# A gated-FFN kernel: second T matrix in 32-row blocks turned by VectorE, and the first batch's h brought to rows through DRAM

**Trace summary.** The page is one execution under the profiler, slowest core; times in us unless marked ns, Lnnn a source line. Parts: engine busy times, 40 slices in busy tenths (PEclk is TensorE's granted clock), DMA queues, the critical chain, the costliest instruction groups (busy, mean ns, idle before and its releaser), DMA issues.

```text
span 297.5 us, 6195 instructions
## 1 busy us (share of the span) xinstructions
PE 293.3 (99%) x2192; PEld 281.1 (94%) x2192; DVE 224.1 (75%) x433; ACT 175.1 (59%) x291; POOL 20.1 (7%) x38
## 2 busy tenths in 40 slices
PE   8999999999999999999999999999999999999996
PEld 7999989999899989999899998999989999899995
DVE  2899878995778947698478985699756996678745
ACT  4688636872487524974348834587346772487532
POOL 0004310000100001000110001100020000200010
PEclk9999999999999999999999999999999999999999
DMA  5998767763525443352633535244361552210001
GB/s 164 306 360 215 184 192 211 227 206 82 130 63 185 140 142 70 106 186 98 161 83 113 169 98 149 71 141 143 103 172 40 149 199 63 86 35 0 3 0 37
DMA packets 49456, 39.30 MB, mean 132 GB/s; under 512 B 17700, under 2 KB 41124, under 8 KB 49444
## 3 DMA queue, kind: packets, MB, share of 16 engines
q1 hardware_dynamic: 48772, 38.29, 43.3%
q0 software_dynamic: 256, 0.52, 0.8%
q10 hardware_dynamic: 416, 0.33, 0.4%
HBM read 34.93 MB, written 3.93 MB: 131 GB/s over the span
## 4 chain that ended last, share of the span: by engine, by line
PE 96%; DVE 1%; issue 1%; ACT 0%; POOL 0%; POOLq 0%; ACTq 0%; DVEq 0%
PE up_gate L794 31%; PE up_lin L794 31%; PE down L809 9%; PE down L810 5%; PE spare L809 4%; PE front L809 4%; PE front L757 3%; PE front L810 2%; PE spare L810 2%; PE up_lin L847 1%; PE down L871 0%; PE down L807 0%; PE down L806 0%; DVE net_sum L712 0%; DVE out_sb L726 0%
## 5 line engine op out<-in xcount | busy, mean ns | idle before, releaser
L794 PE MATMUL up_gate<-hT_split,wi_split 128*128 128x256 f32 x768 | 102.9, 283 | 0.2 <-ACT hT_split L556 0.2
L794 PE MATMUL up_lin<-hT_split,wi_split 128*128 128x256 f32 x768 | 102.6, 283 | 0.0
L794 PEld LDWEIGHTS up_gate<-hT_split,wi_split 128*128 128x128 f32 x768 | 96.8, 192 | 0.8 <-issue 0.4
L794 PEld LDWEIGHTS up_lin<-hT_split,wi_split 128*128 128x128 f32 x768 | 96.8, 192 | 0.0
L651 DVE TENSOR_TENSOR prod<-up_lin,prod 128x512 f32<-128x512 f32 x64 | 44.0, 688 | 29.1 <-PE up_lin L794 21.1
L512 ACT ACTIVATE prod<-up_gate 128x512 f32<-128x512 f32 x64 | 38.2, 597 | 43.8 <-PE up_gate L794 29.6
L500 ACT CAST prod_split<-prod 128x512 fp32r<-128x512 f32 x64 | 39.2, 613 | 9.6 <-DVE prod L651 9.6
L636 DVE TENSOR_TENSOR prod_split<-prod,prod_split 128x512 fp32r<-128x512 f32 x64 | 43.7, 682 | 0.7
L809 PE MATMUL down<-wo_split,prod_split 128*128 128x512 f32 x120 | 42.8, 399 | 0.0
L622 DVE TENSOR_TENSOR wi_split<-raw,wi_split 128x1024 fp32r<-128x1024 f32 x32 | 38.8, 1214 | 1.3 <-ACT wi_split L479 1.2
L810 PE MATMUL down<-wo_split,prod_split 128*128 128x256 f32 x128 | 36.0, 281 | 0.0
(11 more groups left out here) (86 smaller groups left out, 266.4 us busy)
## 6 DMA issues: line engine op xcount, KB each, us to landing
raw<-in_L_cond_Wi_dram SPq DMA_DIRECT2D x32, 512.0 KB, 4.2
raw<-in_L_cond_Wo_dram SPq DMA_DIRECT2D x16, 512.0 KB, 4.2
raw<-in_L_cond_sWi_dram SPq DMA_DIRECT2D x8, 256.0 KB, 6.1
out_dram<-out_sb SPq DMA_DIRECT2D x16, 128.0 KB, 1.7
x_sb<-in_x_dram SPq DMA_DIRECT2D x7, 256.0 KB, 2.9
h_spill<-h_blocks SPq DMA_DIRECT2D x28, 64.0 KB, 1.8
hT_blocks<-h_spill SPq DMA_DIRECT2D x7, 256.0 KB, 2.8
T_blocks<-in_L_cond_T_dram SPq DMA_DIRECT2D x48, 32.0 KB, 2.5
```

Of the source, the lines that this page charges most:

```text
L794: last = nc.tensor.matmul(bank[:, j, :], wi_split[m][:, net, l, c, f * P:(f + 1) * P], hT_split[:, r, c, :], start=i == 0, stop=i == len(t ...
```

**Old kernel.**

| what | value |
|---|---|
| time, median of 3 runs | 300.0 us (299.31 to 300.25) |
| the profiled execution's own time | 299.43 us |
| its span | 297.5 us |
| granted TensorE clock, mean | 1.00 of full speed |
| TensorE busy (matmul) | 293.3 us, 99% |
| VectorE busy | 224.1 us, 75% |
| ScalarE busy | 175.1 us, 59% |
| GpSimd busy | 20.1 us, 7% |
| bytes moved | 39.30 MB, mean 132 GB/s |
| share of TensorE in the chain that ended last | 96% |

**Computes.**

```python
# x: (8, 256, 256); T: (100, 256, 256); Wi0, Wi1: (5, 256, 1024); Wo: (5, 1024, 256)
h = x + einsum('bij,bjk->bik', T[itok_B_1_98 - 1], x)

def gated_ffn(v, wi0, wi1, wo):
    return (gelu(v @ wi0) * (v @ wi1)) @ wo

share  = gated_ffn(h, sWi0, sWi1, sWo)
expert = gated_ffn(h, Wi0[label], Wi1[label], Wo[label])       # label = itok_B_0_2
gate_in = concatenate([expert[:, 0], share[:, 0]], axis=-1)
w = softmax(relu(gate_in @ g0) @ g1)
out = h + expert * w[:, 0] + share * w[:, 1]
```

**Modification.** For batch 1, T is no longer loaded whole into `T_sb` by one transfer of 256 KB and turned by four TensorE transposes into PSUM. It is loaded like the later ones, in eight transfers of 32 KB into `T_blocks`, issued between the shared and the expert Wo pieces, and turned by VectorE in the first batch after the product of tile 4. The first batch's h, turned in blocks, went to `h_keep` in sixteen transfers of 16 KB from SBUF to SBUF; it now goes to DRAM in four transfers, and from there to `h_keep` in four more, issued after the first two weight pieces of batch 2's set are issued. VectorE's `turn_h(1)` waits for the store to DRAM alone, and the first batch's output for the rows.

```diff
+    h0_spill = nc.dram_tensor("h0_spill", (Q, Q, BLK, DC * SC * BLK), FP32, kind="Internal").ap()
...
-        def turned_T(b):
-
-            return spare[:, :, :] if isinstance(b, int) and b == 1 else tT_sb[:, :, :]
...
-            def load_T1():
-
-                step = sp.value_load(steps_sb[0:1, 1:2], min_val=1, max_val=K_STEPS)
-                sp.wait_ge(tT_ready, 1)
-                sp.dma_start(T_sb[:, :, :], T[bass.ds(step - 1, 1), :, :].rearrange("o (a p) k -> p (o a) k", p=P)
-                             ).then_inc(T_landed, 16)
-
-            def swap_h0_blocks():
+            def spill_h0_blocks():
 
                 sp.wait_ge(h0_turned, 1)
-                for g in range(Q):
-                    for q in range(Q):
-                        sp.dma_start(h_keep[g * BLK:(g + 1) * BLK].rearrange("t c (k q r) -> t (c k) q r", k=DC, q=Q)[:, :, q, :],
-                                     h0_blocks[q * BLK:(q + 1) * BLK, g].rearrange("t c k r -> t (c k) r")
-                                     ).then_inc(h0_landed, 16)
+                for q in range(Q):
+                    sp.dma_start(h0_spill[q].rearrange("g t n -> t g n"),
+                                 h0_blocks[q * BLK:(q + 1) * BLK].rearrange("t g c k r -> t g (c k r)")
+                                 ).then_inc(h0_spilled, 16)
+
+            def load_h0_rows():
+
+                sp.wait_ge(h0_spilled, 16 * Q)
+                for q in range(Q):
+                    sp.dma_start(h_keep[:, :, :].rearrange("p c (k q r) -> p (c k) q r", k=DC, q=Q)[:, :, q, :],
+                                 h0_spill[q].rearrange("g t (a r) -> (g t) a r", r=BLK)).then_inc(h0_landed, 16)
...
-            load_T1()
             load_x(1)
             sp.dma_start(g1_sb[:, :, :], g1.rearrange("(c p) n -> p c n", p=P)).then_inc(g1_landed, 16)
-            for n in range(2):
-                for k in WO:
-                    load_piece(n, k, label)
+            for k in WO:
+                load_piece(0, k, label)
+            load_T(1)
+            for k in WO:
+                load_piece(1, k, label)
...
                     if k == swap_after:
+                        if isinstance(b, int) and b == 1:
+                            load_h0_rows()
                         swap_h_blocks(b)
...
-            swap_h0_blocks()
+            spill_h0_blocks()
             load_batch(0, 1)
...
             def turn_T(b):
-                dve.wait_ge(T_blocks_landed, 16 * Q * SC * (b - 1))
+                dve.wait_ge(T_blocks_landed, 16 * Q * SC * b)
...
                 if isinstance(b, int) and b == 1:
-                    dve.wait_ge(h0_landed, 16 * Q * Q)
+                    dve.wait_ge(h0_spilled, 16 * Q)
...
-                    if t == TURN_T.get(kind) and kind == "middle":
+                    if t == TURN_T.get(kind):
                         turn_T(b + 1)
...
                 if kind == "first":
-                    dve.wait_ge(h0_landed, 16 * Q * Q)
+                    dve.wait_ge(h0_landed, 16 * Q)
...
-                    if t == TURN_T.get(kind) and kind == "first":
-                        turn_T1()
...
                 if kind == "first":
-                    pe.wait_ge(tT_lo_done, 2)
                     down_chunk(kind, 1, SHARED).then_inc(down_shared_ready[1], 1)
...
-            def turn_T1():
-
-                pe.wait_ge(T_landed, 32)
-                for j in range(SC):
-                    for a in range(SC):
-                        last = nc.tensor.transpose(spare[:, j, a * P:(a + 1) * P], T_sb[:, a, j * P:(j + 1) * P], ident)
-                last.then_inc(T_turned, 1)
```

More of the change, by code:

```diff
@@ L145, in conditioned_residual_kernel @@
         tT_ready, x_hi_done, tT_hi_done = sem("tT_ready"), sem("x_hi_done"), sem("tT_hi_done")
-        h0_turned, h0_landed = sem("h0_turned"), sem("h0_landed")
+        h0_turned, h0_spilled, h0_landed = sem("h0_turned"), sem("h0_spilled"), sem("h0_landed")
         T_blocks_landed, T_turned = sem("T_blocks_landed"), sem("T_turned")
@@ L455, in T_hi @@
                 act.wait_ge(T_turned, b)
-                nc.scalar.copy(tT_split[:, HI], turned_T(b)).then_inc(tT_hi_done, 1)
+                nc.scalar.copy(tT_split[:, HI], tT_sb[:, :, :]).then_inc(tT_hi_done, 1)
             def keep_h(b):
@@ L574, in T_lo @@
                 dve.wait_ge(tT_hi_done, b + 1)
-                nc.vector.tensor_tensor(tT_split[:, LO], turned_T(b), f32(tT_split[:, HI]), ALU.subtract
+                nc.vector.tensor_tensor(tT_split[:, LO], tT_sb[:, :, :], f32(tT_split[:, HI]), ALU.subtract
                                         ).then_inc(tT_lo_done, 1)
             def turn_T(b):
-                dve.wait_ge(T_blocks_landed, 16 * Q * SC * (b - 1))
+                dve.wait_ge(T_blocks_landed, 16 * Q * SC * b)
                 wait(dve, tT_lo_done, b)
```

**Forecast.** TensorE was taken as the bound, busy 293.3 of 297.5 us. A stall of 1.5 to 2 us less 0.4 to 0.6 for the transposes gave plus 1.3 us on 300.0: 301.3 us, range 299.5 to 303.3.

**After the run.** The kernel needs nearly the same time, 0.48% more.

The changed kernel takes 301.34 us (median of 15 runs, 300.22 to 303.89) against 299.64 us before (15 runs, 299.13 to 300.31). The ratio on record is 1.0048, with a 95% interval of 1.0035 to 1.0062: slower by half a per cent (the quotient of the two medians, 1.0057, lies inside the interval). The experiments further down were measured beside new runs of the kernel before, whose median was then 300.15 us (23 runs) and, for the last two, 300.25 us (21 runs). So each of them is judged by its ratio to those runs, and not against 299.64 us. The span of the profiled execution grew from 297.5 to 299.3 us.

A forecast was written before the change was run, and what follows sets the result against it.

The forecast's parts named there:

- The removed transposes: In TensorE's stream in the first batch: dropping the four transposes of the second T saves 0.6 us at most, 0.4 to 0.6 summed.
- The landing of T: Block transfers queued behind the shared Wo pieces, issued from 17.2 us, were estimated to be there at 26.5 to 27 us.
- The stall: First batch: T blocks arriving after about 25.0 us hold up VectorE, then the h product, costing 1.5 to 2 us.
- The pushed-back expert Wo: Expert Wo pieces, issued only at about 25 us, should still be split before TensorE needs them near 39; no cost.
- The h transfers: Removing the sixteen h transfers and VectorE's wait for them, off the path, is worth nothing by itself.
- The strongest rival in the prediction: T blocks are issued quickly, land before 25 us, no stall, 299.6 us; no own chance, within 0.3% was given 0.39.

**Why the prediction was right, and where it was mis-sized.**

**The main cause.** The change is slower (301.34 us against 299.64, ratio 1.0048) because the eight small transfers of the second T come too late. They are issued behind about 1 MB of shared Wo (and what was ahead of that) on a queue whose transfer engines are full until about 23 us. Their issue takes 7.4 us, and the last lands at 27.1 us, where VectorE wants to turn them at 25.0. VectorE waits 2.08 us in program order, and TensorE, which is otherwise always busy, stands still for 1.64 and 0.20 us. Two runs show it. With those transfers issued about 3.4 us earlier, ahead of x and the shared Wo, the kernel took 299.94 us, against 300.15 us for the kernel before in the same comparison (ratio 1.0004, 0.9987 to 1.0021), with no wait of VectorE for T and none of TensorE behind it. With three quarters of the shared Wo transfer left out and nothing moved, the blocks were issued in 4.7 us and the kernel took 299.43 us, against 300.25 us (0.9971, 0.9953 to 0.999).

The Trainium skill, page "DMA: Bandwidth & Descriptors", section "Queues, rings and completion order", states that each transfer engine consumes the descriptors of a ring in order. By that, what is queued ahead of a small transfer delays it; the two runs agree (7.4 us of issue in the changed kernel, 4.7 us with 0.79 MB less ahead).

**The removed transposes.** The prediction gave them 0.6 us at most, and 0.4 to 0.6 us in the sum. In the kernel before they held TensorE's stream for 0.43 us, and where T comes in time the rest of batch 0 is 0.28 to 0.29 us shorter than before. The term was right in kind and somewhat too large.

**The landing of T.** The prediction let the blocks be issued from 17.2 us, which is the end of the shared Wo issues and not, as it says, the place of the expert Wo issues (18.33); they began at 17.85. It took the pace from eight equal transfers later in the kernel before, 9.3 us to issue behind four large pieces, corrected it for a smaller backlog, and said that they land at 26.5 to 27 us. It was 27.1.

**The stall, the term that was mis-sized.** The prediction put it at 1.5 to 2 us, the landing less 25.0, and let each microsecond count in full, since the turn itself takes up the slack before the h product. That held: VectorE waited 2.08 us, and batch 0 behind the opening took 36.67 us, 2.18 us more than with the shared Wo cut to a quarter, where T came in time and its low part was ready only 0.15 us before the h product. So stall and gain were 2.18 and 0.29 us, where the sum had 1.5 to 2 and 0.4 to 0.6. The net was forecast at plus 1.3 us; batch 0 grew by 1.89 us, and the medians differ by 1.70 us. That the predicted 301.3 us and the measured 301.34 us agree is luck: the forecast added 1.3 us to 300.0 us, the median of three runs, and in the comparison the kernel before took 299.64 us. The way was right; the sum was 0.4 us short and the base 0.4 us high.

**Where the stall shows.** The prediction let it pass through VectorE to the h product. Most of it came half a tile earlier: the second half of tile 6 needs the low part of an expert Wi piece, and VectorE's program has that split behind the turn of T. With the turn moved one tile down, VectorE no longer waited for the blocks and the wait before tile 6's second half went, but the turn itself was then too late and 0.72 us came before the h product. The kernel took 301.67 us, against 300.15 us before (1.0055, 1.0035 to 1.0075), no better than the change as it was. The order chose the place of the wait, and no gain from it is shown; why three of its four runs were slower than the profiled one stays open.

**The pushed-back expert Wo.** The prediction had them issued at about 25 us without harm. They were issued at 25.35, and TensorE waits for nothing in the down chunks of the changed kernel.

**The h transfers: a step that was too simple.** The prediction said that removing the sixteen transfers and VectorE's wait for them is worth nothing by itself. By itself that is so: with only the first batch's h sent through DRAM, and T as before, the kernel took 299.73 us (ratio to before 0.9998, 0.9979 to 1.0016). But the two parts are not independent. With T in blocks and the sixteen transfers kept it took 304.01 us (1.0128, 1.0108 to 1.0149), 3.9 us more than before. The slow issues of T push the sixteen h transfers, which SyncE issues behind them, from 21.2 to 25.0 us; VectorE's wait for them grows from 1.14 to 3.36 us and reaches TensorE in batch 0 and again in batch 1. So the h part is worth 0.8% (about 2.4 us) once T comes in blocks. The prediction's sum was not hit by this because it priced the combined kernel, in which that wait is gone; a sum over the parts would have missed by over 2 us. Issuing T early does not heal this alone: with T early and the sixteen transfers kept, the kernel took 302.25 us (1.0061, 1.0042 to 1.008), with 3.13 us of wait for h.

The Trainium skill, page "DMA: Bandwidth & Descriptors", section "Rules for kernel authors", advises to join small transfers, and says that under 64 KB one pays mostly overhead. Here the sixteen transfers of 16 KB took SyncE 10.88 us to issue before, and the four stores and four loads of 64 KB that replace them 2.03 and 3.77 us. The trace agrees that joining them saves issue time, 5.80 us in all against 10.88; no run here shows where the bound lies.

**The strongest rival in the prediction**, blocks landing before 25 us and a time of 299.6 us, did not occur in the changed kernel. It is what both runs without the lateness gave (299.94 and 299.43 us, where the kernel before took 300.15 and 300.25).

**What to carry to other kernels.**

When work moves from a busy engine to an idle one, price the arrival of its data first: here 0.3 us of TensorE were bought with eight transfers on a full queue, and their lateness cost it 2.2 us. On a queue issued in program order, every slow issue also delays all that stand behind it, so an edit to one transfer can turn another's harmless wait (1.14 us) into a costly one (3.36 us); look at all consumers behind it. Measure the parts of a change alone and together, since here 0% and plus 1.3% made plus 0.5%.

**What the runs showed of the hardware that was not expected.**

- The time that SyncE needs to issue a transfer depends on what is queued. One 32 KB transfer of T took from 0.316 us (the median is 0.317) to 2.37 us in the changed kernel. The sixteen of 16 KB took at least 0.586 us each in the kernel before, more than each of the 32 KB ones at best.
- Once the large transfers had drained, the last T blocks moved at 75 GB/s (23 to 25 us) with the transfer engines 43% busy, against 336 GB/s from 19 to 21 us, with the weights ahead of them. The lateness thus has two parts: the backlog, and a slow tail behind it. What sets the pace of the tail was not tested.
- The changed kernel's runs spread over 3.7 us, those of the kernel before over 1.2 us in the same comparison. But a spread is not special to it: the kernel before spread over 2.8 us in a later comparison (21 runs), and the one with only the h part over 3.3 us. In the changed kernel transfers stand in the chain of waits that ended last (3% of the span for the transfers, 3% for their issue), and before they did not. Whether that has to do with the spread was not tested.
